# The tail of a recurrent scan: readout ahead of the early count, the last but one quad ahead of the last, deviations and column copy in other places

## The chip, the cores and the metric

One core of one Trainium2 chip. The metric is the device time of one launch in microseconds; the time before is the median of three runs. One more run was profiled, and every row of the trace is from that one.

## The reference, cut to what matters

Three layers add onto x (64 samples, 32 positions, width 128): a cross attention, a gated recurrent cell, and a mixture of 8 experts in which each token goes to one expert. The change lies where the second hands over to the third.

```python
# recurrent cell, step t of 32; S is (batch, 4 blocks, 32, 32)
Sq = einsum('bnij,bj->bni', S_new, q_t)
block_out = Sq * (Sq * sigmoid(Sq))
out_t = einsum('bn,bnd->bd', sm, block_out)
...
x = x + stack(out_t) @ W_out.T
# experts
h = layernorm(x)
expert_idx = argmax(softmax(h @ Wr))
p_max = max(softmax(h @ Wr))
x = x + p_max * (gelu(h @ W1[expert_idx] + b1) @ W2[expert_idx] + b2)
```

## The kernel before

x stands as 128 features by 2048 tokens, token number t * 64 + sample. The scan runs the 32 positions in order. DVE carries the state; POOL multiplies the new state by the query (QP, L1041) and TensorE sums it: the readout of a position is 16 products with the identity, in two halves of 8 (each product shows in the profile as two MATMUL records). ACT copies the sum out (`sq_out`).

Four positions make a quad of 256 tokens (NQ = 8 quads). For each quad TensorE, ACT and POOL do a fixed series, one piece per step of the scan and two quads behind it: `quad_sum` (identity products that bring the readouts together), `sum_out` on ACT (sigmoid and square), the weighting on POOL, or for the last quad on DVE (L1433, L1438), `quad_halves`, `halves_out`, `quad_out` (product with W_out), the adding to x, `quad_centre` (the product that takes the mean away), `end_centre_out` (copy and square), and eight narrow products for the router's logits and the variance (`quad_logits`, `end_logits`), which `logits_out` copies. The last two quads, a = 6 and b = 7, don't fit into the steps and are finished behind the scan, in an order written out by hand for each engine.

Behind it tokens are sorted by expert. They are 16 chunks of 128 tokens; the first ten, EARLY, are routed while the last quads are finished, the other six, LATE, afterwards. For either part: DVE's `choose` finds the best expert; `count_chunks` on TensorE sums each expert's tokens per chunk into a column (bank 0) and the ranks within a chunk; DVE's `column_out` copies the column to SBUF; `prefix_chunks` adds it up over chunks; DVE turns that into a slot for each token (`to_slots`). ACT's `deviations` takes the square root of the variances, `scale_logits` on DVE inverts it and scales the logits, ACT takes exp, `weights` sums. `token_rows(c)` transposes 4 chunks of the centred x and of x to token-major form in two banks; DVE (`rows_out`, c = 0 and 1) or ACT (`scaled_row`, `x_rows`, c = 2 and 3) writes them to SBUF. POOL then scatters each chunk's rows (128 of 258 words) to DRAM by slot, 16 indirect DMAs on its queue in order (L1077), and SP loads the sorted rows back in 23 tiles (L315). A tile's products run on TensorE at L682 (hidden) and L692 (result).

SP also loads all W1 (L305) once the state's buffer is free, and all W2 (L308) over `xc` and `xn`, once all four `token_rows` are done (tx_mm at 4) and the last logits are made (r_mm at 1).

Each engine works through its own list in order; a semaphore wait holds all that follows it. ACT's functions need a table, and a load stands automatically ahead of an activation whose table is not in place: `af(table_of, ...)` is a dummy activation on one column that brings a table early. Square and copies need no table of their own.

The lists that the change touches are TensorE's behind the scan (L612 on for the helpers, from the readout of T - 2 to the LATE prefix), ACT's from the Sigmoid dummy (L896) to the late rows, and DVE's from the EARLY `choose` to the LATE one.

Of the kernel before, what the change touches and what calls it, by code (L numbers as in the profile page):

```python
# [14 lines left out]
T = 32  # L15
# [23 lines left out]
NQ = T // QS  # L39
EARLY = slice(0, 10)  # L40
LATE = slice(10, TOK // D)
# [22 lines left out]
def build(nc, xT, ctxT, cst_d, w1_d, w2_d, out_d, sorted_d):  # L64
# [5 lines left out]
    with ExitStack() as ctx:  # L70
# [252 lines left out]
        def _(pe):  # L323
# [187 lines left out]
            def quad_halves(q, to):  # L511
                pe.wait_ge(bo_ok, q + 1)
                for k in range(QS):
                    last = mm(to[0:G2 * N_ST, 128 + k * NB:128 + (k + 1) * NB],
                              kq[:, k, :, :].rearrange("p g i -> p (g i)"), C("sum_halves"),
                              start=True, stop=True)
                return last
# [4 lines left out]
            def quad_out(q, to, k=0, onto_x=False):  # L522
                return mm(to[:, QC], cst[0:G2 * N_ST, COL["wout"][0]:COL["wout"][1]], boT[:, k, :], start=not onto_x, stop=True)

            def quad_centre(q, to):
                return mm(to[:, QC], centre_w[:, :], x[:, bass.ds(QT * q, QT)], start=True, stop=True)

            def quad_logits(to):
                for k in range(2):
                    at = cols(k, D)  # L530
                    o = LG + k * (E + 1)
                    mm(to[:, o:o + E], xcq[:, at], C("wr"), start=True, stop=True)
                    last = mm(to[:, o + E:o + E + 1], xsq[:, at], C("mean")[:, 0:1], start=True, stop=True)
                return last
# [22 lines left out]
            def readout(t, pos, half):  # L557

                if half == 0:
                    pe.wait_ge(qp_ok, 2 * t + 2)  # L560
                    if pos >= 1:
                        pe.wait_ge(sq_sb, t)
                for m in range(16 * half, 16 * half + 16, 2):
                    last = mm(bank[3][:, 0:4 * N_ST], C("ident"),  # L564
                              QP[:, pos % 2, :, :, m:m + 2].rearrange("p g i j -> p (g i) j"),
                              start=(m == 0), stop=(m == N_ST - 2))
                if half:
                    last.then_inc(sq_mm, 1)
# [31 lines left out]
            def token_rows(c, xc_bank, x_bank):  # L600
                for k in range(4):
                    tr(xc_bank[:, k * D:(k + 1) * D], xc[:, cols(4 * c + k, D)], C("ident"))
                for k in range(4):
                    last = tr(x_bank[:, k * D:(k + 1) * D], x[:, cols(4 * c + k, D)], C("ident"))
                last.then_inc(tx_mm, 1)

            def end_logits(q, to):
                for k in range(2):
                    o = LG + k * (E + 1)
                    mm(to[:, o:o + E], xc[:, cols(2 * q + k, D)], C("wr"), start=True, stop=True)  # L610
                    last = mm(to[:, o + E:o + E + 1], xn[:, cols(2 * q + k, D)], C("mean")[:, 0:1], start=True, stop=True)
                return last  # L612
# [7 lines left out]
            def prefix_chunks(r, at):  # L620
                n = (r.stop - r.start) * E
                of_all = counts[0:n, 0:1].to_broadcast([n, 128])
                mm(bank[4][:, at:at + n], of_all, chunks_below[0:n, :, :].rearrange("p t e -> p (t e)")[:, 0:n],
                   start=False, stop=True)
                mm(bank[4][:, at + n:at + n + E], of_all, same_expert[0:n, :], start=True, stop=True).then_inc(count_mm, 1)
# [2 lines left out]
                readout(T - 2, T - 2, half)  # L628
            pe.wait_ge(st_ok, G2 * (T + 1))
            token_rows(0, bank[5], bank[6])  # L630
            pe.wait_ge(best_ok, 1)
            count_chunks(EARLY, 0)
            for half in range(2):
                readout(T - 1, T - 1, half)
            pe.wait_ge(column_sb, 1)
            prefix_chunks(EARLY, 0)
            pe.wait_ge(dlt_ok, 2 * T)
            quad_halves(a, bank[1]).then_inc(end_mm, 1)
            pe.wait_ge(slot_out, T - 7)
            pe.wait_ge(sq_sb, T)  # L640
            for k in range(2):
                last = mm(bank[2][:, QC], C("ident"), SQ2[:, k, QS * b:T, :].rearrange("p t x -> p (t x)"),
                          start=(k == 0), stop=(k == 1))
            last.then_inc(end_mm, 1)
            quad_logits(bank[7]).then_inc(end_mm, 1)
            pe.wait_ge(end_sb, 1)
            quad_halves(b, bank[1]).then_inc(end_mm, 1)
            quad_out(a, bank[3]).then_inc(end_mm, 1)
            pe.wait_ge(rows_sb, 1)
            token_rows(1, bank[5], bank[6])  # L650
            pe.wait_ge(end_sb, 4)
            quad_out(b, bank[0], 1).then_inc(end_mm, 1)
            pe.wait_ge(x2_ok, 1)
            quad_centre(a, bank[3]).then_inc(end_mm, 1)
            pe.wait_ge(x2_ok, 2)
            quad_centre(b, bank[0]).then_inc(end_mm, 1)
            pe.wait_ge(end_sb, 5)
            end_logits(a, bank[2]).then_inc(end_mm, 1)
            pe.wait_ge(end_sb, 6)
            end_logits(b, bank[1]).then_inc(r_mm, 1)  # L660
            pe.wait_ge(rows_sb, 2)
            token_rows(2, bank[5], bank[6])
            token_rows(3, bank[7], bank[3])
            pe.wait_ge(best_ok, 2)
            count_chunks(LATE, 128)
            pe.wait_ge(column_sb, 2)
            prefix_chunks(LATE, 128)
            pe.wait_ge(late_rows, 2)
            pe.wait_ge(slot_ok, 2)

# [38 lines left out]
        def _(act):  # L709
# [81 lines left out]
            def sq_out(t, pos):  # L791
                act.wait_ge(sq_mm, t + 1)
                nc.scalar.copy(SQ2[:, :, bass.ds(t, 1), :].rearrange("p k o x -> p (o x) k"),
                               bank[3][:, 0:4 * N_ST].rearrange("p (x k) -> p x k", k=2)).then_inc(sq_sb, 1)
# [17 lines left out]
            def halves_out(frm, k=0):  # L812
                return nc.scalar.copy(boT[:, k, :], frm[0:G2 * N_ST, QC])

            def logits_out(q, frm):
                return nc.scalar.copy(lgv[:, bass.ds(2 * q, 2), :].rearrange("p k e -> p (k e)"), frm[:, LG:LG + 2 * (E + 1)])
# [61 lines left out]
            def end_centre_out(q, frm):  # L878
                nc.scalar.copy(xc[:, q * QT:(q + 1) * QT], frm[:, QC])
                return af(xn[:, q * QT:(q + 1) * QT], frm[:, QC], ACT.Square)  # L880
# [13 lines left out]
            act.wait_ge(rt, 3)  # L894
            af(eexp[:, EARLY, :], elog[:, EARLY, :], ACT.Exp).then_inc(rt_exp, 1)
            af(table_of[:, :], C("eps"), ACT.Sigmoid)  # L896
            sq_out(T - 1, T - 1)
            act.wait_ge(end_mm, 1)
            halves_out(bank[1]).then_inc(end_sb, 1)
            act.wait_ge(end_mm, 2)  # L900
            sum_out(b, bank[2]).then_inc(end_sb, 1)
            act.wait_ge(end_mm, 3)
            logits_out(a - 1, bank[7]).then_inc(end_sb, 1)
            act.wait_ge(end_mm, 4)
            halves_out(bank[1], 1).then_inc(end_sb, 1)
            act.wait_ge(end_mm, 7)
            end_centre_out(a, bank[3]).then_inc(end_sb, 1)
            act.wait_ge(end_mm, 8)
            end_centre_out(b, bank[0]).then_inc(end_sb, 1)
            act.wait_ge(end_mm, 9)  # L910
            logits_out(a, bank[2]).then_inc(end_sb, 1)
            act.wait_ge(r_mm, 1)
            logits_out(b, bank[1]).then_inc(end_sb, 1)
            act.wait_ge(rstd_ok, 1)
            act.wait_ge(tx_mm, 3)
            for k in range(8, EARLY.stop):
                scaled_row(k, bank[5], k - 8)
            x_rows(2, bank[6]).then_inc(late_rows, 1)
            act.wait_ge(end_sb, 8)
            deviations(LATE)  # L920
            act.wait_ge(rt, 6)
            af(eexp[:, LATE, :], elog[:, LATE, :], ACT.Exp).then_inc(rt_exp, 1)
            act.wait_ge(rstd_ok, 2)
# [180 lines left out]
        def _(dve):  # L1104
# [288 lines left out]
                v.tensor_copy(tok_row[:, k, D:2 * D], bank[6][:, :].rearrange("p (k d) -> p k d", k=4)).then_inc(rows_sb, 1)  # L1393

            def add_output(q, frm, part):
                dve.wait_ge(end_mm, 4 + part)
                at = slice(q * QT, (q + 1) * QT)
                v.tensor_tensor(x[:, at], x[:, at], frm[:, QC], ALU.add).then_inc(x2_ok, 1)

# [7 lines left out]
            def to_slots(r, from_zero):  # L1407
# [5 lines left out]
            choose(EARLY)  # L1413
            v.tensor_copy(tok_row[:, :, 2 * D:2 * D + 1], C("tok_no").unsqueeze(2)).then_inc(row_ok, 1)
            scale_logits(EARLY, 1)
            column_out(EARLY, 1)
            rows_out(0)
            weights(EARLY, 1)

            earlier, totals = prefix(EARLY, 0)  # L1420
# [7 lines left out]
            link(v.tensor_tensor(epos[:, EARLY, :], earlier, tbase[:, :].unsqueeze(1).to_broadcast([128, n, E]), ALU.add))  # L1428
            to_slots(EARLY, epos[:, EARLY, :])

            q = slice(T - QS, T)
            dve.wait_ge(end_sb, 2)
            v.tensor_tensor(kq[:, :, :, :].rearrange("p t g i -> p (t g) i"), kq[:, :, :, :].rearrange("p t g i -> p (t g) i"),  # L1433
# [2 lines left out]
            dve.wait_ge(own_sq, 1)  # L1436
            dve.wait_ge(bo_ok, NQ - 1)
            v.tensor_tensor(kq[:, :, :, :], kq[:, :, :, :], BT[:, q, :, :], ALU.mult).then_inc(bo_ok, 1)  # L1438

            add_output(NQ - 2, bank[3], 1)  # L1440
            add_output(NQ - 1, bank[0], 2)
            rows_out(1)

            v.tensor_tensor(next_free[:, :], tbase[:, :], totals, ALU.add).then_inc(link_ok, 1)
            v.scalar_tensor_tensor(room[:, :], tiles[:, :], float(D), totals, ALU.mult, ALU.subtract).then_inc(link_ok, 1)
# [11 lines left out]
            link(v.scalar_tensor_tensor(tile_ex[:, :].unsqueeze(2), ecmp2[:, :, E - 1:E], -float(E), tile_ex[:, :].unsqueeze(2), ALU.mult,  # L1457
                                        ALU.add))

            dve.wait_ge(end_sb, 8)  # L1460
            choose(LATE)
            scale_logits(LATE, 2)
            column_out(LATE, 2)
            earlier, totals = prefix(LATE, 128)
            n = TT - LATE.start
            dve.wait_ge(count_mm, 2)
# [139 lines left out]
```

## Time and profile before

| | us |
|---|---|
| median of three runs | 743.85 |
| lowest, highest | 743.26, 745.35 |
| the profiled execution | 742.58 |
| its span, first to last instruction | 740.5 |
| TensorE busy in the span | 649.8 (88%) |
| DVE busy | 578.6 (78%) |
| ACT busy | 428.2 (58%) |
| POOL busy | 522.3 (71%) |

The shares are means over stages of quite different kinds: attention to about 285, the scan to 640, the tail to 684, the expert tiles to the end. TensorE's granted clock is 0.968 over the span; one is 2.4 GHz, 0.50 is 1.2 GHz. In a row of the trace a matrix product of 32-bit numbers shows as two MATMUL records, and a line number is that of the helper in which the instruction stands: L564 readout, L602 and L604 `token_rows`, L617 and L618 `count_chunks`, L623 and L625 `prefix_chunks`, L514 `quad_halves`, L642 the quad sum of b, L523 `quad_out`, L526 `quad_centre`, L532 and L533 `quad_logits`, L610 and L611 `end_logits`.

### The profile page before, as it was taken

The numbers are of one execution on the slowest core, as the hardware profiler recorded it, in microseconds if no ns is written. First come the engines' busy times: TensorE is split into PE (matmuls) and PEld (weight loads), VectorE is DVE, ScalarE is ACT, GpSimd is POOL, SyncE is SP. The second block draws the span as 40 slices with busy tenths as digits, with TensorE's granted clock in tenths as the row PEclk, the third lists the DMA queues.
The fourth block names the chain that finished last, engine by engine and source line by source line (L and its number), as shares of the span: only waits on it lengthen the run. The fifth ranks groups of instructions, "written<-read, shape, count | busy, mean of one in ns | idle before, by whom it ended". The sixth has DMA issues, their size and how long they took to land.

```text
span 740.5 us, 17180 instructions
## 1 busy us (share of the span) xinstructions
PE 649.8 (88%) x5725; PEld 531.7 (72%) x5725; DVE 578.6 (78%) x1003; ACT 428.2 (58%) x1102; POOL 522.3 (71%) x428
## 2 busy tenths in 40 slices
PE   7799999999999979777888889898998888890996
PEld 5377777776777757447877888787888788870996
DVE  2577777777777754899999999999999999743674
ACT  3387777777777735654454544556445555532664
POOL 1187877787778740658888898988888888643344
PEclk9799999999999999999999999999999999975899
DMA  9122233222233294000000000000000000225331
GB/s 181 28 55 54 51 54 53 54 52 53 53 54 53 54 158 82 1 0 1 1 1 1 1 2 1 1 0 0 0 0 0 0 0 0 96 76 199 81 96 44
DMA packets 44557, 31.30 MB, mean 42 GB/s; under 512 B 14400, under 2 KB 42624, under 8 KB 44144
## 3 DMA queue, kind: packets, MB, share of 16 engines
q1 hardware_dynamic: 43024, 27.29, 18.1%
q0 software_dynamic: 1504, 3.62, 1.4%
q8 instruction: 18, 0.29, 0.2%
q14 instruction: 11, 0.09, 0.0%
HBM read 22.70 MB, written 8.20 MB: 42 GB/s over the span
## 4 chain that ended last, share of the span: by engine, by line
PE 43%; DVE 37%; issue 13%; DVEq 2%; POOL 2%; ACT 1%; DMA 1%; POOLq 0%; SPq 0%; ACTq 0%
DVE P L1304 10%; DVE pair L1321 9%; DVE pair L1330 8%; PE bank L415 7%; PE pair L404 6%; PE bank L392 5%; PE bank L431 5%; PE bank L376 4%; PE bank L433 4%; DVE S L1311 3%; DVE dlt L1316 2%; PE pair L477 2%; DVEq L1502 1%; PE bank L682 1%; PE bank L380 1%
## 5 line engine op out<-in xcount | busy, mean ns | idle before, releaser
L498 PE MATMUL bank<-P,cst 128*128 128x128 f32 x1024 | 145.2, 286 | 45.8 <-DVE P L1304 45.8
L498 PEld LDWEIGHTS bank<-P,cst 128*128 128x128 f32 x1024 | 124.2, 191 | 63.1 <-DVE P L1304 60.1
L1032 POOL TENSOR_TENSOR A<-S,now 128x1024 f32<-128x1024 f32 x64 | 122.3, 1912 | 55.4 <-DVE S L1311 36.7
L1041 POOL TENSOR_TENSOR QP<-S,now 128x1024 f32<-128x1024 f32 x64 | 150.1, 2365 | 1.3 <-PE bank L564 0.8
L738 ACT ACTIVATE rowf<-pair,nmx 128x257 f32<-128x257 f32 x256 | 118.0, 474 | 25.6 <-DVE nmx L1138 25.6
L970 POOL TENSOR_TENSOR rowf<-rowf,rinv 128x1028 f32<-128x1028 f32 x64 | 121.6, 1900 | 2.4 <-DVE rinv L1154 2.4
L564 PE MATMUL bank<-QP,cst 128*128 128x128 f32 x1024 | 121.8, 275 | 0.1
L805 ACT ACTIVATE pair<-pair 128x1024 f32<-128x1024 f32 x64 | 64.5, 1008 | 97.5 <-DVE pair L1330 95.0
L1138 DVE TENSOR_REDUCE nmx<-pair 128x2 f32<-128x514 f32 x128 | 82.7, 688 | 48.6 <-PE pair L404 48.6
L564 PEld LDWEIGHTS bank<-QP,cst 128*128 128x128 f32 x1024 | 119.0, 191 | 0.5 <-issue 0.5
L1311 DVE SCALAR_TENSOR_TENSOR S<-pair,wown,SP 128x1024 f32<-128x1024 f32 x64 | 82.0, 1281 | 2.9 <-ACT pair L805 1.1
L1321 DVE TENSOR_TENSOR pair<-dlt,bank 128x1024 f32<-128x1024 f32 x64 | 78.7, 1229 | 2.2
L1330 DVE TENSOR_TENSOR pair<-pair,A 128x1024 f32<-128x1024 f32 x64 | 78.5, 1227 | 1.1
L1304 DVE TENSOR_TENSOR P<-S,bank 128x1024 f32<-128x1024 f32 x64 | 77.6, 1212 | 0.1
L851 ACT ACTIVATE SP<-S,omw 128x1024 f32<-128x1024 f32 x64 | 72.2, 1153 | 3.7 <-DVE S L1311 3.3
L415 PE MATMUL bank<-cst,rowf 128*128 128x128 f32 x512 | 66.8, 273 | 1.3 <-POOL rowf L970 1.1
L979 POOL TENSOR_TENSOR pv<-vlast,rowf 128x128 f32<-128x128 f32 x64 | 26.0, 406 | 50.7 <-PE bank L433 42.5
L415 PEld LDWEIGHTS bank<-cst,rowf 128*128 128x128 f32 x512 | 58.2, 142 | 1.8 <-POOL rowf L970 1.3
L731 ACT ACTIVATE Ksb<-bank,cst 128x257 f32<-128x257 f32 x64 | 30.5, 476 | 38.2 <-PE bank L376 38.2
L738 ACT ACTIVATION_READ_ACCUMULATOR rowf<-pair,nmx 128x1 f32 x256 | 51.9, 203 | 0.0
L392 PEld LDWEIGHTS bank<-cst,ctxr 128*128 128x128 f32 x256 | 34.3, 195 | 20.6 <-ACT Ksb L731 19.0
L404 PE MATMUL pair<-Ksb,qbd 32*128 32x257 f32 x512 | 46.9, 436 | 1.8 <-ACT Ksb L731 1.2
(237 smaller groups left out, 1078.8 us busy)
## 6 DMA issues: line engine op xcount, KB each, us to landing
ctxr<-in_ctxT_dram SPq DMA_DIRECT2D x64, 129.0 KB, 2.8
vlast<-sorted_dram SPq DMA_DIRECT2D x64, 64.0 KB, 2.9
sorted_in<-sorted_dram SPq DMA_DIRECT2D x23, 129.0 KB, 2.1
sorted_dram<-cst SPq DMA_DIRECT2D x2, 1472.0 KB, 16.3
S<-in_w_dram SPq DMA_DIRECT2D x1, 2048.0 KB, 8.2
xcn<-in_w_dram SPq DMA_DIRECT2D x1, 2048.0 KB, 8.3
out_dram<-cst SPq DMA_DIRECT2D x1, 1472.0 KB, 15.0
cst<-in_cst_dram SPq DMA_DIRECT2D x1, 1343.0 KB, 12.3
```

What stands on the lines that cost most here:

```text
L404: last = mm(bank[4 + g][:, 0:S_CTX], qbd[r, pos % 2, :, :], Ksb[r, pos % 2, :], start=True, stop=True)
L415: last = tr(bank[half][:, k * 128:(k + 1) * 128], P[:, pos % 4, 2 * half + g, c * KCH:(c + 1) * KCH], C("ident"))
L498: last = mm(part, C("minus"), P1[:, g, :, m:m + 4], start=(m == 0), stop=(m == N_ST - 4))
L564: last = mm(bank[3][:, 0:4 * N_ST], C("ident"), QP[:, pos % 2, :, :, m:m + 2].rearrange("p g i j -> p (g i) j"), start=(m == 0), stop=(m = ...
L738: last = af(P[:, pos % 4, g, :], bank[4 + g][:, 0:S_CTX], ACT.Exp, bias=nmx[:, pos % 2, g:g + 1], accum_out=rsum[:, pos % 2, g:g + 1])
L970: pool.tensor_tensor(P[:, pos % 4, :, :], P[:, pos % 4, :, :], rinv[:, pos % 2, :].unsqueeze(2).to_broadcast([128, NG, S_CTX]), ALU.mult). ...
L1032: pool.tensor_tensor(A[:, g, :, :], S[:, pos % 2, g, :, :], now[:, pos % 2, g, :].unsqueeze(2).to_broadcast([128, N_ST, N_ST]), ALU.mult). ...
L1041: pool.tensor_tensor(QP[:, pos % 2, g, :, :], S[:, (pos + 1) % 2, g, :, :], now[:, pos % 2, 2:3, :].to_broadcast([128, N_ST, N_ST]), ALU.m ...
L1304: v.tensor_tensor(P1[:, g, :, :], S[:, pos % 2, g, :, :], key_rows(pos, g), ALU.mult).then_inc(p1_ok, 1)
L1311: v.scalar_tensor_tensor(flat(S[:, (pos + 1) % 2, g, :, :]), pair[g][:, :, :].rearrange("p a f -> p (a f)"), wown[:, bass.ds(t, 1), g], fl ...
L1321: v.tensor_tensor(pair[g][:, :, :].rearrange("p a (i j) -> p (a i) j", j=N_ST), dlt[:, g, :].unsqueeze(2).to_broadcast([128, N_ST, N_ST]), ...
L1330: v.tensor_tensor(psg, psg, A[:, g, :, :], ALU.add).then_inc(arg_ok, 1)
```

## The change

No operation of the computation goes or comes, but for one dummy activation. TensorE: the first half of the last readout goes ahead of the wait for `best_ok` and the early count; quad a's halves follow the count at once; the second half of the readout stands behind the early prefix; quad a's output goes to bank 7 ahead of the quad sum of b, and its centring ahead of the logits of quad 5 (which go to bank 0); quad b's output stands in bank 3; the last token rows (`token_rows(3)`) stand behind the late prefix. ACT: the copy of quad a's halves goes ahead of the last `sq_out`; `end_centre_out(a)` goes ahead of two copies; a dummy Sqrt activation is put behind the copy of b's halves; `deviations(LATE)` goes ahead of chunks 8 to 11. DVE: the early column is copied behind `rows_out(0)`, the late one ahead of `scale_logits`; the adding of a stands ahead of b's weighting; the adding of b and `rows_out(1)` stand behind the arithmetic for the tiles.

```diff
             token_rows(0, bank[5], bank[6])
+            readout(T - 1, T - 1, 0)
             pe.wait_ge(best_ok, 1)
             count_chunks(EARLY, 0)
-            for half in range(2):
-                readout(T - 1, T - 1, half)
+            pe.wait_ge(dlt_ok, 2 * T)
+            quad_halves(a, bank[1]).then_inc(end_mm, 1)
             pe.wait_ge(column_sb, 1)
             prefix_chunks(EARLY, 0)
-            pe.wait_ge(dlt_ok, 2 * T)
-            quad_halves(a, bank[1]).then_inc(end_mm, 1)
+            readout(T - 1, T - 1, 1)
+            pe.wait_ge(end_sb, 1)
+            quad_out(a, bank[7]).then_inc(end_mm, 1)
             pe.wait_ge(slot_out, T - 7)
             pe.wait_ge(sq_sb, T)
...
             last.then_inc(end_mm, 1)
-            quad_logits(bank[7]).then_inc(end_mm, 1)
-            pe.wait_ge(end_sb, 1)
+            pe.wait_ge(x2_ok, 1)
+            quad_centre(a, bank[7]).then_inc(end_mm, 1)
+            quad_logits(bank[0]).then_inc(end_mm, 1)
             quad_halves(b, bank[1]).then_inc(end_mm, 1)
-            quad_out(a, bank[3]).then_inc(end_mm, 1)
             pe.wait_ge(rows_sb, 1)
             token_rows(1, bank[5], bank[6])
-            pe.wait_ge(end_sb, 4)
-            quad_out(b, bank[0], 1).then_inc(end_mm, 1)
-            pe.wait_ge(x2_ok, 1)
-            quad_centre(a, bank[3]).then_inc(end_mm, 1)
+            pe.wait_ge(end_sb, 5)
+            quad_out(b, bank[3], 1).then_inc(end_mm, 1)
             pe.wait_ge(x2_ok, 2)
-            quad_centre(b, bank[0]).then_inc(end_mm, 1)
-            pe.wait_ge(end_sb, 5)
-            end_logits(a, bank[2]).then_inc(end_mm, 1)
+            quad_centre(b, bank[3]).then_inc(end_mm, 1)
+            pe.wait_ge(end_sb, 3)
+            end_logits(a, bank[7]).then_inc(end_mm, 1)
             pe.wait_ge(end_sb, 6)
             end_logits(b, bank[1]).then_inc(r_mm, 1)
             pe.wait_ge(rows_sb, 2)
             token_rows(2, bank[5], bank[6])
-            token_rows(3, bank[7], bank[3])
             pe.wait_ge(best_ok, 2)
             count_chunks(LATE, 128)
             pe.wait_ge(column_sb, 2)
             prefix_chunks(LATE, 128)
+            pe.wait_ge(end_sb, 7)
+            token_rows(3, bank[7], bank[3])
...
             af(table_of[:, :], C("eps"), ACT.Sigmoid)
-            sq_out(T - 1, T - 1)
             act.wait_ge(end_mm, 1)
             halves_out(bank[1]).then_inc(end_sb, 1)
-            act.wait_ge(end_mm, 2)
+            sq_out(T - 1, T - 1)
+            act.wait_ge(end_mm, 3)
             sum_out(b, bank[2]).then_inc(end_sb, 1)
-            act.wait_ge(end_mm, 3)
-            logits_out(a - 1, bank[7]).then_inc(end_sb, 1)
             act.wait_ge(end_mm, 4)
+            end_centre_out(a, bank[7]).then_inc(end_sb, 1)
+            act.wait_ge(end_mm, 5)
+            logits_out(a - 1, bank[0]).then_inc(end_sb, 1)
+            act.wait_ge(end_mm, 6)
             halves_out(bank[1], 1).then_inc(end_sb, 1)
-            act.wait_ge(end_mm, 7)
-            end_centre_out(a, bank[3]).then_inc(end_sb, 1)
+            af(table_of[:, :], C("eps"), ACT.Sqrt)
             act.wait_ge(end_mm, 8)
-            end_centre_out(b, bank[0]).then_inc(end_sb, 1)
+            end_centre_out(b, bank[3]).then_inc(end_sb, 1)
             act.wait_ge(end_mm, 9)
-            logits_out(a, bank[2]).then_inc(end_sb, 1)
+            logits_out(a, bank[7]).then_inc(end_sb, 1)
             act.wait_ge(r_mm, 1)
             logits_out(b, bank[1]).then_inc(end_sb, 1)
+            act.wait_ge(end_sb, 8)
+            deviations(LATE)
             act.wait_ge(rstd_ok, 1)
...
             x_rows(2, bank[6]).then_inc(late_rows, 1)
-            act.wait_ge(end_sb, 8)
-            deviations(LATE)
             act.wait_ge(rt, 6)
...
             def add_output(q, frm, part):
-                dve.wait_ge(end_mm, 4 + part)
+                dve.wait_ge(end_mm, 2 if part == 1 else 7)
...
             scale_logits(EARLY, 1)
+            rows_out(0)
             column_out(EARLY, 1)
-            rows_out(0)
             weights(EARLY, 1)
...
             to_slots(EARLY, epos[:, EARLY, :])
+            add_output(NQ - 2, bank[7], 1)
             q = slice(T - QS, T)
             dve.wait_ge(end_sb, 2)
...
-            add_output(NQ - 2, bank[3], 1)
-            add_output(NQ - 1, bank[0], 2)
-            rows_out(1)
...
+            add_output(NQ - 1, bank[3], 2)
+            rows_out(1)
             dve.wait_ge(end_sb, 8)
             choose(LATE)
+            column_out(LATE, 2)
             scale_logits(LATE, 2)
-            column_out(LATE, 2)
```

## Rows read from the trace of the kernel before

**Rows 1.** Chain of waits, 643 to 682 (start us, us, what).

```profile
643.62 0.30 PE bank L617 x2
...
644.21 5.24 PE bank L564 x32
...
649.80 0.61 PE bank L514 x8
650.41 1.07 PE bank L642 x4
...
653.88 0.62 PE bank L523 x2
...
655.84 1.15 PE bank L523 x2
656.99 2.00 PE bank L526 x4
...
662.46 0.95 PE pair L602 x4
...
665.49 1.28 ACT L883
...
667.61 0.07 DVE counts L1381
...
668.37 0.17 DVE over L1467
...
672.46 1.07 POOL sorted_dram L1077
...
679.01 2.63 DMA sorted_dram<-rowf,slotu
```

**Rows 2.** Timeline of DVE, 639 to 664 (start, us, instruction, [idle before <- releaser]).

```profile
639.80 2.37 DVE L1363 TENSOR_TENSOR eeq<-lgv,emax 128x80 f32<-128x80 f32 x1
...
644.09 0.68 DVE L1391 TENSOR_TENSOR rowf<-pair,rstd 128x512 f32<-128x512 f32 x1
...
657.03 0.42 DVE L1398 TENSOR_TENSOR x<-x,bank 128x256 f32<-128x256 f32 x1 [2.06 <-PE bank L523]
...
660.05 0.19 DVE L1457 SCALAR_TENSOR_TENSOR tile_ex<-ecmp,tile_ex 128x23 f32<-128x23 f32 x1
...
663.85 0.21 DVE L1367 TENSOR_TENSOR eeq<-eeq,efirst 128x48 f32<-128x48 f32 x1
```

**Rows 3.** Timeline of POOL, the last QP product and the first scatter.

```profile
639.70 2.36 POOL L1041 TENSOR_TENSOR QP<-S,now 128x1024 f32<-128x1024 f32 x1 [0.51 <-DVE S L1311]
...
652.92 1.20 POOL L1077 DMA_INDIRECT sorted_dram<-rowf,slotu  x1 [9.45 <-DVE slotu L1410]
```

**Rows 4.** Timeline of TensorE, the readout of position 30.

```profile
637.24 3.83 PE L564 MATMUL bank<-QP,cst 128*128 128x128 f32 x32
```

**Rows 5.** Windows (stretch, us, busy PE, PEld, DVE, ACT, POOL (records), clock, DMA share, GB/s).

```profile
642.00:644.05 2.05, 0.43 (x5) 0.43 (x5) 1.85 (x9) 0.80 (x1) 1.39 (x3) 1.00 0.55 112
...
652.30:655.05 2.75, 1.82 (x16) 1.45 (x17) 1.17 (x3) 0.53 (x2) 1.83 (x2) 1.00 0.13 48
655.05:662.40 7.35, 7.35 (x28) 5.57 (x27) 3.08 (x11) 1.49 (x5) 5.14 (x6) 0.50 0.26 90
```

**Rows 6.** Timeline of ACT, the scalings of chunks 10 to 15.

```profile
668.55 1.64 ACT L886 ACTIVATE rowf<-pair,rstd 128x128 f32<-128x128 f32 x6
```

**Rows 7.** DMA issues: W2's load; scatters of 665 to 668.5; of 672 to 680 (count, us to landing).

```profile
xcn<-in_w_dram SPq DMA_DIRECT2D x1, 2048.0 KB, 8.3
...
sorted_dram<-rowf,slotu POOLq DMA_INDIRECT x2, 7.5
...
sorted_dram<-rowf,slotu POOLq DMA_INDIRECT x6, 2.6
```

**Rows 8.** Chain of waits, the hidden products of the first and a late tile.

```profile
684.92 1.80 PE bank L682 x8
...
723.61 1.16 PE bank L682 x8
```

## The prediction, as made before the change was run

> **What bounds the kernel now.** I read the chain of waits first, then the windows of the granted clock, then the timelines of TensorE, DVE, ACT and POOL, and last the DMA issues. All times are microseconds from the start of the span. The edit lies between 640 and 673; the scan before it and the expert tiles behind it are untouched.
>
> In the chain the reader is to see that this tail is one string of dependent pieces, most of them on TensorE: readout, last quad sum, two outputs, two centrings, the narrow logit products, four groups of token rows, then ACT's table load, DVE's slot arithmetic, six scatters, one DMA landing [rows 1]. What counts is when the first late scatter starts (672.46); from there to the end nothing is edited. Two things inflate the string. First, TensorE idles before the early count: DVE's comparison L1363 takes 2.37 [rows 2] beside POOL's last QP product, which ends at 642.06 [rows 3]. Second, the clock: TensorE was busy 0.43 of the 2.05 us before the readout [rows 5], which then took 5.24 for its 32 records [rows 1], where 32 of the same took 3.83 at full clock [rows 4]; it was busy 1.82 of the 2.75 us before 655.05 and ran at a granted clock of 0.50 (1.2 of 2.4 GHz) in the 7.35 us behind that [rows 5].
>
> **Part by part**, at full clock unless I say otherwise.
>
> 1. *First half of the readout ahead of the count.* It needs both QP halves, there at 642.06 [rows 3], and lasts 3.83 / 2 = 1.9 [rows 4]: 642.1 to 644.0. The count then starts at 644.0, not 643.62 [rows 1]; it takes 0.3.
>
> 2. *Quad a's halves, and the column copied behind the token rows.* Eight records, 0.6 [rows 1], to 644.9. The prefix needs the column, and DVE now makes two 0.68 copies from 644.09 first [rows 2], so it comes at 645.4: a new wait of 0.5 on TensorE, uncovered. Queued behind it are the second half of the readout and all the rest. The prefix takes 0.35 (the gap between the readout's end at 649.45 and 649.80, [rows 1]), to 645.8 in place of 649.8. The early slots come 4.0 sooner, and POOL's first scatter at 648.9, not 652.92 [rows 3].
>
> 3. *Second half, output a, quad sum.* 1.9, 0.6 and 1.07 [rows 1, 4]: the sum ends at 649.4, against 651.48. Of these 2.1 us about 1.4 is the clock. Here I assume that it holds: the 1.7 us pause in front of the early fall is now filled but for some 0.7. Output a costs 0.6 here and is gone later. Its adding on DVE (0.42, [rows 2]) fits ahead of the wait for the last square.
>
> 4. *To the halves of b.* From the sum's end to theirs it took 2.40 (651.48 to 653.88, [rows 1]), through ACT and DVE; the same now, to 651.8. Quad a's centring (0.5, half of one of two that took 2.00 at half clock) and eight records of logits (0.87 at full clock, a quarter of the 3.47 us that sixteen took at half clock from 658.99 to 662.46, [rows 1]) lie inside those 2.40 and cost nothing. Take that cover away (half clock) and they cost 2.7 against some 1.75 of pause, 1.0 too much.
>
> 5. *To the last logits.* Behind 653.88 came output a 0.62, rows 1.33, output b 1.15, two centrings 2.00, logits 3.47: 8.58. Now: rows 1.0 (half of twice 0.95), output b 0.6, the add on DVE and its hops 0.5, one centring 0.5, logits 1.75 [rows 1, 2]: 4.4, ending at 656.2 instead of 662.46. The add is a new wait: everything behind the centring of b waits for it, where formerly a's centring stood between. DVE reaches it after small operations that formerly ran from about 658.6 (the add from 657.03 and two copies) to 660.24, 1.6 us [rows 2]; from the end of b's square products at 651.0 they last to 652.6, before output b is there at 653.4, so DVE waits for TensorE and not the other way.
>
> 6. *From the last logits to the late slots.* Before: 3.03 to the table load, then 2.88 to L1467 at 668.37 [rows 1]: 5.9. Now the deviations need no load, since the table comes in ACT's pause, and wait for no token rows. What is late next is DVE's choice, over 1.6 after the logits (664.06 against 662.46, [rows 1, 2]): 657.8. Token rows 2 (1.0 at full, 1.9 at half clock) are hidden by it. Count 0.3, copy 0.15 and prefix 0.7 follow (667.61 to 668.37 for the last two, [rows 1]): L1467 at 659.0, against 668.37.
>
> 7. *Who starts the late scatters.* Three engines come in together. DVE: 4.09 from L1467 to the scatter [rows 1], 663.1. POOL: token rows 1 leave DVE at 655.1 (the add at 653.9, then the two copies), and scatters that start 1.31 apart (679.01 less 672.46, over 5, [rows 1]) put the first late one, seventh from there, at 655.4 + 6 × 1.31 = 663.2. So POOL's queue is a floor: with everything else earlier still, no more than these 9.2 can come. ACT: token rows 2 are there at 657.2, then 1.1 for chunks 8 and 9 and the copy (formerly 664.36, twice 0.95 after 662.46, to 665.49, [rows 1]), the exp table 1.28 and 0.25 make 659.9; token rows 3, now behind the prefix, are there at 660.9 if that stretch has half clock; six scalings 1.64 [rows 6] and a copy of 0.5: 663.0. So the scatter starts at about 663.2: 9.2 sooner.
>
> ACT's table load takes 1.28 and its user starts at once (L883, [rows 1]). The Trainium skill (ScalarE: Activation LUTs, What ACT_TABLE_LOAD costs) adds a drain of some 1.4 us to each switch; by that ACT would have its exp at 661.3 and the sum would be 8.8, not 9.2. The row decides here.
>
> The sum: 2.1 (step 3) + 4.2 (step 5) + 3.1 (step 6) less 0.2 for step 7 is 9.2. The profiled execution took 742.58, 2.08 over its span of 740.5; it would take 733.4. The median of the runs, 743.85, is 1.27 above it, so I take 743.85 - 9.2 = 734.7.
>
> Bounds of what the trace does not show. The clock of the second half: at full clock 9.2; at half from 651.7 on, steps 5 and 6 cost 1.0 + 0.55 + 0.5 + 1.75 + 0.5 more, and the start comes 4.1 to 4.3 later, a gain of 5. I take full clock to the logits, the nearer row being the readout's own (3.83), with pauses of 0.5 left. Scatters beside a weight load: between nothing and the 4.9 us below.
>
> **The rivals.**
>
> *The clock falls in the second half.* For: it fell behind a stretch with a pause of 1 us and many narrow products [rows 5], and the second half still has both. Against: the wide sum, centring and output now follow each other closely, with pauses of half that length. Gain 5, 738.8.
>
> *The scatters meet the weight load.* W2's load waits on SP's queue for the last token rows, now moved behind the prefix: it is issued at 660.9 and lands 8.3 later [rows 7], at 669.2, with the late scatters from 663.2 beside it. The first tile, near 675.7, doesn't wait for it. For: the two scatters issued beside it took 7.5 us to land, the six clear of it 2.6 [rows 7]. Against: the last scatter is issued at 669.8, when the load has landed, and what has piled up (six of 129 KB, 128 rows of 258 words, against 2048 KB) should be gone by then. If the last takes 7.5 as well, 4.9 is lost; if POOL can't go on issuing until the load has landed, the late scatters start at 669.2, only 3.3 sooner: 740.5. The Trainium skill (DMA: Bandwidth & Descriptors, on arbitration) has each engine alternate between queues packet by packet; by that nothing stalls. The 7.5 speaks against it.
>
> *Both together.* At half clock the load is issued at 664.9 and lands at 673.2; scatters from there end at 682.4, where they ended at 681.64: no change, 744.6. A change that does nothing is this case.
>
> *Slower: the clock in the expert tiles.* Place: the 23 tiles. At half clock the hidden products of one took 1.80, at full 1.16 [rows 8]; with the result products as much again, 1.3 a tile. Were it to stay low for seven tiles more than before, the 9.2 would be gone; nine make 746.4. Against: the pause of TensorE ahead of them is not longer than before (some 16 us, from 668.4 to 684.9, [rows 1, 8]; now 661 to 676).
>
> **How the numbers follow.** Forecast 0.52, clock 0.26, weight load 0.14, both 0.04, slower 0.04. A measurement of this kernel can tell about 0.3% (2.2 us) from no change; the first three cases are all faster by more: 0.92, 0.04, 0.04. The range takes in the first two and the milder end of the third. Its low end is 733.0: the early pause that is filled may also remove what put the median 1.27 over the profiled execution, and 0.4 more. Its high end is 739.7: half clock, with 0.9 lost at a scatter.
>
> **What would show it.** In the profile of the changed kernel: readout products from 642.1, clock at 1.00 between 644.8 and 648.2; a TensorE pause of about 0.5 before L1423's counterpart; quad sum's end near 649.4; last logits near 656.2; a Sqrt load around 652 with nobody waiting; no load between the last logits and the deviations; first late scatter at 663 with POOL busy until then; last landing near 672.4. I am wrong if the clock is 0.50 before 655, if the late scatters land over 4 us after issue, or if late rows come more than 1 us after the slots.

## The result, and the profile after

The changed kernel takes 738.94 us (median of 6, 737.06 to 740.84) against 743.28 (6 runs, 739.99 to 745.35): ratio 0.9943 with a 95% interval of 0.9915 to 0.9972, which is 4.2 us less, and by the interval anything from 2.1 to 6.3. Timed again below it has 0.9912 (0.9876 to 0.9948). I had forecast 9.2 us. The direction held, the size did not.

The profiled execution took 737.06, its span is 735.1; before, 742.58 and 740.5. To compare tails I measure all times from the start of the early comparison (L1363 before, L1365 now), which stood at 639.80 and stands at 642.03: 2.2 us later, with nothing edited ahead of it. "Tail" is from here on the time from that start to the first late scatter. The edit moves line numbers by one or two: L644 is now the quad sum of b, and what I call L1467 below, DVE's first operation on the late slots, is L1469 here. Chain of waits of the changed kernel (start, us, what):

```profile
648.26 1.89 PE bank L564 x16
650.16 0.62 PE pair L523 x2
650.78 1.07 PE bank L644 x4
...
653.51 0.68 PE bank L514 x8
...
655.95 0.43 DVE x L1400
...
656.42 0.70 PE bank L526 x2
...
658.71 0.23 PE bank L611 x2
...
660.24 0.22 DVE eeq L1369
...
660.51 0.32 PE bank L617 x2
660.83 0.59 PE pair L618 x2
661.42 0.59 PE pair L623 x2
662.01 0.36 PE pair L625 x2
662.37 1.04 PE pair L602 x4
663.41 0.87 PE bank L604 x4
...
664.37 1.66 ACT rowf L887 x6
666.03 0.49 ACT rowf L890
...
666.54 0.04 POOLq L1095
666.58 0.73 issue
667.31 0.97 POOL sorted_dram L1079
```

The quad sum ends 9.8 after the early comparison (651.85) where it ended 11.7 after it [rows 1]; the last logits at 16.9 instead of 22.7; the first late scatter at 25.3 instead of 32.7: 7.4 us. The chain ends differently: before, the slots came last (L1467, [rows 1]); now the rows of chunks 10 to 15 on ACT do, and those wait for token rows 3. Windows (stretch, us, busy PE, PEld, DVE, ACT, POOL, clock, DMA share, GB/s), as in [rows 5]:

```profile
644.20:646.30 2.10, 1.95 (x18) 1.95 (x18) 1.90 (x9) 0.83 (x1) 1.43 (x3) 1.00 0.61 125
...
657.10:659.50 2.40, 2.40 (x24) 2.35 (x23) 0.77 (x3) 1.31 (x5) 1.35 (x2) 1.00 0.22 79
659.55:664.35 4.80, 4.19 (x19) 3.30 (x17) 2.96 (x18) 2.63 (x5) 3.58 (x5) 0.50 0.27 96
```

TensorE now works through the stretch in which it had been idle, its clock holds to the last logits, and it falls (to 0.50, 1.2 GHz) for the late count, the prefix and token rows 3. DMA issues, W2's load, then all six late scatters, then the last three of them (us to landing, the median where there are several):

```profile
xcn<-in_w_dram SPq DMA_DIRECT2D x1, 2048.0 KB, 9.7
...
sorted_dram<-rowf,slotu POOLq DMA_INDIRECT x6, 4.7
...
sorted_dram<-rowf,slotu POOLq DMA_INDIRECT x3, 3.4
```

The load is slower than the 8.3 of [rows 7], and so are the late scatters beside it: in order they took 6.0, 5.4, 5.1, 4.3, 3.4 and 2.8 to land, where the median was 2.6 before. But the tiles wait for the last landing, and the last scatter took 2.8: from the first late scatter (667.31) to SP's first tile load (676.45) it takes 9.1, as before (9.2).

### The profile page after: what moved, and what is told of

Same layout as the page of the kernel before. It is cut to its first block and busy times, and to the rows that moved or that the text cites. A ratio compares the mean times of both kernels' runs of the same rounds, so it can differ in the third digit from the quotient of the medians.

```text
span 735.1 us, 17180 instructions
## 1 busy us (share of the span) xinstructions
PE 646.9 (88%) x5725; PEld 529.0 (72%) x5725; DVE 578.9 (79%) x1003; ACT 428.7 (58%) x1103; POOL 522.8 (71%) x428
## 5 line engine op out<-in xcount | busy, mean ns | idle before, releaser
L564 PEld LDWEIGHTS bank<-QP,cst 128*128 128x128 f32 x1024 | 117.4, 188 | 0.9 <-issue 0.5
```

The source lines that it names most:

```text
L564: last = mm(bank[3][:, 0:4 * N_ST], C("ident"), QP[:, pos % 2, :, :, m:m + 2].rearrange("p g i j -> p (g i) j"), start=(m == 0), stop=(m = ...
```

## The experiments

The table collects all profiles, one execution each: times from the start of the early comparison, worked out from the timelines. "Falls at" is where the granted clock goes to 0.50 for the first and, if it rose again before the late scatters, the second time. The ratio is to the kernel before, run beside it, over all runs and not only the profiled one.

| kernel | quad sum ends | last logits end | L1467 | first late scatter | falls at | ratio (95%) |
|---|---|---|---|---|---|---|
| before | 11.7 | 22.7 | 28.6 | 32.7 | 5.0, 15.3 | |
| before_again | 11.7 | 22.7 | 28.6 | 32.7 | 5.0, 15.2 | 0.9995 (0.9967 to 1.0022) |
| before_third | 10.1 | 18.1 | 23.5 | 27.6 | 19.2 | |
| before_fourth | 11.7 | 23.2 | 29.5 | 33.6 | 4.5, 14.7 | |
| after | 9.8 | 16.9 | 20.4 | 25.3 | 17.6 | 0.9943 (0.9915 to 0.9972) |
| after_again | 9.8 | 16.9 | 20.4 | 25.3 | 18.1 | 0.9912 (0.9876 to 0.9948) |
| after_third | 9.8 | 16.9 | 20.1 | 25.0 | 19.0 | |
| half_alone | 8.6 | 16.6 | 21.6 | 25.7 | 22.6 | 0.9967 (0.9937 to 0.9997) |
| late_alone | 11.7 | 20.3 | 23.9 | 28.8 | 5.3, 18.9 | 0.9983 (0.9948 to 1.0018) |
| before_busy | 10.1 | 18.1 | 23.3 | 27.4 | 22.7 | 0.9940 (0.9905 to 0.9975) |
| after_busy | 9.8 | 16.9 | 19.7 | 23.75 | 22.1 | 0.9889 (0.9847 to 0.9931) |
| after_busy_again | 9.8 | 16.9 | 19.6 | 23.74 | 22.1 | 0.9901 (0.9866 to 0.9936) |
| rows3_first | 9.8 | 17.5 | 22.9 | 27.0 | 16.1 | 0.9879 (0.9835 to 0.9922) |
| dev_late | 9.8 | 16.9 | 21.1 | 25.2 | 18.6 | 0.9926 (0.9894 to 0.9958) |

**Both kernels again.** No edit.

> The kernel before, unchanged, once more. The profile of the change shows its tail (start of the EARLY comparison to the first late scatter) 7.4 us shorter than before (25.3 against 32.7), but everything ahead of the tail 2.2 us later. Theory CLOCK: what lies ahead of the tail differs from one execution to the next, whatever the kernel, by single falls of the granted clock; then the scan (first state product to the EARLY comparison) takes anything from 330.0 to about 331.5 here too, and the tail is 32.7 give or take 2 with where the clock falls. Theory UPSTREAM: the change makes the scan slower; then this run has 330.0 again. Ratio 1.000 within 0.003 under both.

> The changed kernel, unchanged, once more. CLOCK: the tail is 25.3 within 0.5 if the clock holds to the late count, and 2 to 4 us longer if it falls sooner; the scan may be 330.0 as well as 331.5; ratio 0.991 to 0.995. UPSTREAM: the scan is 331.4 again, the tail 25.3. TAIL VARIES (rival to both): the order is good for 7.4 only at a lucky phase of the clock and the tail here is 27 or more.

The scan (first state product to the early comparison) took 330.1 in before_again and 332.4 in after_again, 330.0 and 331.5 in the first pair. That alone would also suit UPSTREAM, but dev_late below, the changed kernel but for ACT's order, has 330.0 again, and the fourth profile of the kernel before has 332.3. What goes with it is the clock: over all 14 profiles, of either order, the scan takes 330.0 to 330.2 where the granted clock never falls in it (four), 330.9 to 331.5 where it falls once (eight), and 332.3 or 332.4 where it falls twice (two). In the profile of the change it falls once, and this is the window:

```profile
321.70:325.10 3.40, 3.18 (x15) 3.18 (x16) 2.73 (x4) 2.70 (x4) 1.92 (x2) 0.50 0.00 0
```

So the 1.4 us in the scan are not the change's. The tail of the changed kernel repeats to 0.01 us.

**The kernel before, twice more, and the changed one a third time.** No edit.

> The kernel before, unchanged, for one more profile of its tail. Two profiles had the same tail, 32.7 from the EARLY comparison to the first late scatter, with falls of the clock at 5.0 and 15.2 in it; the same order with the clock held had 27.4. The mean of 53 runs of before lies 5.6 over that of 13 of the changed kernel, whose tail was 25.3 twice: so the mean tail of before should be near 31. Theory PLACE OF THE FALLS: where the falls lie differs between executions, and this tail is anything from 27.4 to 33, by the number of TensorE pieces at half clock. Rival FIXED: the tail is 32.7 whatever the execution, and what is missing in the medians is chance ahead of the tail.

> The same as the run ahead of it, for a fourth profile: PLACE OF THE FALLS has at least one of the two under 32, FIXED has 32.7 in both.

> The changed kernel, unchanged, for a third profile of its tail: 25.3 if the clock falls at 17 to 18 after the EARLY comparison as in the first two; if it falls by 16 or sooner, 26.5 to 28; if not before the late rows, 23.8 as with the three products in the pauses.

PLACE OF THE FALLS: the tails are 27.6 and 33.6, the second 0.6 above the span that this theory had given. Windows of before_third: the pause ahead of the early count, the readout behind it, and the stretch from the halves of b to token rows 3; then the pause at the same place in the first profile of before; then the readout in the chain of before_third, and the same line in that of before_fourth:

```profile
644.60:646.30 1.70, 0.14 (x2) 0.14 (x3) 1.59 (x7) 0.73 (x1) 1.33 (x3) 1.00 0.81 154
646.80:650.70 3.90, 3.90 (x37) 3.88 (x36) 1.47 (x4) 1.92 (x4) 0.00 (x0) 1.00 0.96 410
...
655.10:662.30 7.20, 7.04 (x48) 5.59 (x46) 4.66 (x18) 2.56 (x10) 5.43 (x6) 0.95 0.31 109
```

```profile
642.05:643.75 1.70, 0.13 (x2) 0.13 (x2) 1.60 (x7) 0.75 (x1) 1.34 (x3) 1.00 0.64 125
```

```profile
646.75 3.63 PE bank L564 x32
```

```profile
649.93 5.25 PE bank L564 x32
```

One and the same program, with the same pause of TensorE, keeps its clock behind that pause in one execution (739.3 us in all) and loses it in three (748.4 in the slowest). Mean of four tails before: 31.6 (27.6 to 33.6); of three after: 25.2 (25.0 to 25.3), 6.5 less.

**The pauses filled, in both orders.**

> The kernel before with three products that nobody reads, put into two pauses of TensorE: 1.6 us ahead of the early count, 0.8 us ahead of the halves of b. Everything that the output needs stays in the old order. Theory CLOCK: a good part of what the change gave in the profile is the clock that it holds (1.4 us in the readout, some 4.8 from the quad output to token rows 3), not work moved away; then this old order has a tail (EARLY comparison to first late scatter) of 26.5 to 28 instead of 32.7, with no fall before the late count. Theory ORDER: the 7.4 us are work moved away from the path; then the tail is 31 or more even if the clock holds.

```diff
             token_rows(0, bank[5], bank[6])
+            fill(bank[7], 512, 384)
             pe.wait_ge(best_ok, 1)
...
+            fill(bank[3], 448)
             pe.wait_ge(end_sb, 1)
             quad_halves(b, bank[1]).then_inc(end_mm, 1)
```

`fill(to, *widths)` multiplies the identity by so many columns of x into a free bank, and nothing reads it. Windows, from the fill to the count and from the halves of b to token rows 3:

```profile
643.30:646.60 3.30, 3.12 (x20) 2.02 (x18) 3.10 (x9) 1.68 (x2) 2.61 (x3) 1.00 0.34 79
...
654.20:660.30 6.10, 5.93 (x41) 4.35 (x42) 3.49 (x12) 1.78 (x6) 4.70 (x5) 1.00 0.25 87
```

CLOCK: the old order, with only unread work added, has 27.4 and a ratio of 0.9940, within the interval of the whole change's. Of the 7.4 us of the profile pair 5.2 (32.66 less 27.42) are therefore to be had by the clock alone. That the tail is 27.4 to 27.6 at a held clock, two profiles show (this one and before_third, without any fill). That the fill is what holds it, one profile could not show, since one of four held without it; the 12 timings speak for it, as they are faster by 0.25% at least with nothing added but unread work.

> The changed kernel with three products that nobody reads in its three pauses of 0.45 to 0.58 us (ahead of the halves of b, ahead of the centring of b, ahead of the late count). CLOCK: the clock holds over the late count and token rows 3, which took 1.9 and 1.95 at half clock; at full clock about 1.1 and 1.0, so late rows come 1.7 sooner and the first late scatter meets POOL's own floor: tail 23.5 to 23.9 instead of 25.3. Rival: the fall there comes from the narrow logit products, not from the pauses; then the tail stays at 25.3, or 25.5 with the products in the way.

> The changed kernel with the three unread products in its pauses, timed once more, as the version to carry on: tail 23.75 in its first profile, ratio 0.989. Expected: tail 23.8 to 25.3, ratio 0.987 to 0.991. If the first ratio was luck ahead of the tail, it comes to 0.993 or more, like the first timing of the changed kernel.

```diff
             quad_logits(bank[0]).then_inc(end_mm, 1)
+            fill(bank[3], 224)
...
             quad_out(b, bank[3], 1).then_inc(end_mm, 1)
+            fill(bank[2], 256)
...
             token_rows(2, bank[5], bank[6])
+            fill(bank[2], 256)
```

Timeline of TensorE in after_busy_again, the late count, prefix and token rows 3:

```profile
657.92 0.25 PE L617 MATMUL bank<-cst,eeq 128*48 128x1 f32 x2 [0.22 <-DVE eeq L1376]
658.10 0.42 PE L618 MATMUL pair<-eeq,cst 128*128 128x48 f32 x2
658.45 0.42 PE L623 MATMUL pair<-chunks_below,counts 48*128 48x48 f32 x2
658.71 0.35 PE L625 MATMUL pair<-same_expert,counts 48*128 48x8 f32 x2
658.99 0.66 PE L602 MATMUL pair<-cst,xcn 128*128 128x128 f32 x4
659.48 0.60 PE L604 MATMUL bank<-cst,x 128*128 128x128 f32 x4
```

From the count to the end of token rows 3 it takes 2.2 (660.08 less 657.92), in the changed kernel 3.8. The tail is 23.75 in both profiles, 1.2 to 1.5 under the changed kernel's: as expected. This is the best tail of all, better than both kernels'. The two ratios lie on the good side of the changed kernel's two, but the intervals overlap, so by the runs alone it isn't shown to beat that one.

Against before_busy it gives what the order is worth when the clock holds in both: 27.42 less 23.75, 3.7 us, and the two ratios, 0.9940 and 0.9889, lie 3.8 us apart, though their intervals overlap. Here, too, the three engines of the prediction's step 7 come in together: in after_busy ACT's rows end at 666.90, DVE's slots and weights at 667.00, POOL's last early scatter at 667.17, and the late one starts at 667.78. The price shows behind that: from the first late scatter to the first tile load 10.1 and 9.4 instead of 9.1. The six scatters start as close together as before; it is the last one's landing, nearer to W2's load, that took 3.58 and 2.88 instead of 2.76. Chains of after_busy and after_busy_again:

```profile
674.25 3.58 DMA sorted_dram<-rowf,slotu
```

```profile
669.65 2.88 DMA sorted_dram<-rowf,slotu
```

**One part alone.**

> The kernel before with one part of the change alone: the first half of the last readout ahead of the early count. My prediction's steps: 1.5 us of pause filled, and the clock held in the second half of the readout, which is worth up to 1.4 more: first scatter 1.5 to 2.9 us after fewer us from the EARLY comparison than 13.1 (so 10.2 to 11.6), tail 32.7 to 29.8 or 31.2. Rival: the pause filled here comes back as a later fall of the clock, and the tail stays at 32 or more.

```diff
+            readout(T - 1, T - 1, 0)
             pe.wait_ge(best_ok, 1)
             count_chunks(EARLY, 0)
-            for half in range(2):
-                readout(T - 1, T - 1, half)
+            readout(T - 1, T - 1, 1)
```

The tail is 25.7, under both expectations, since the clock held to 22.6 here, through the whole second half as well. Against before_busy and before_third, the old order at a held clock, it is 1.7 to 1.9 less: this is what moving the half takes off the path. The ratio of 0.9967 gives about 2.5 us on the mean, which leaves room for some clock.

> The kernel before with the late part alone: Sqrt table early, LATE deviations at once, column copied ahead of the scaling, token rows 3 behind the late prefix. Prediction's step 6: 3.1 us less from the last logits to the first of the late slot operations; less what token rows 3 hold back on ACT behind the prefix (step 7). If late rows bind: from the last logits to the first late scatter 10.0 in before, here 8.4 to 8.9 with the clock at half; if the slots bind, 6.9. So the tail is 31.1 or 29.6.

```diff
-            token_rows(3, bank[7], bank[3])
...
             prefix_chunks(LATE, 128)
+            token_rows(3, bank[7], bank[3])
...
             halves_out(bank[1], 1).then_inc(end_sb, 1)
+            af(table_of[:, :], C("eps"), ACT.Sqrt)
...
             logits_out(b, bank[1]).then_inc(end_sb, 1)
+            act.wait_ge(end_sb, 8)
+            deviations(LATE)
...
             x_rows(2, bank[6]).then_inc(late_rows, 1)
-            act.wait_ge(end_sb, 8)
-            deviations(LATE)
...
             choose(LATE)
+            column_out(LATE, 2)
             scale_logits(LATE, 2)
-            column_out(LATE, 2)
```

From the last logits to L1467 3.65 instead of 5.90; from there to the scatter 4.90 instead of 4.09. The late rows bind, at 8.55 from the last logits, as the first of the two expectations has it. Its 28.8 in all also holds a clock that fell later than in the first profile of before (18.9 for 15.3). The ratio doesn't tell it from no change. Three moves are in it (deviations, token rows 3, column copy), so the 2.25 us gained between the last logits and L1467 belong to all three together; rows3_first and dev_late undo two of them singly.

**One part undone.**

> The changed kernel with token rows 3 put back ahead of the late count, as before the change. In the changed kernel the late rows (ACT) end 0.8 us after the late slots' last operation on DVE, and ACT waited 1.6 for token rows 3. Theory ROWS BIND: here ACT has them 3 us sooner, ends its rows at 22.9 after the EARLY comparison, the count comes 0.5 later, the slots end at 24.2; the first late scatter at 24.9 instead of 25.3, and W2's load is issued 3 us sooner. Rival: the products ahead of the count cost the slots the full 1.0 or 2.0 us, and the tail is 25.5 to 26.5.

```diff
             token_rows(2, bank[5], bank[6])
+            pe.wait_ge(end_sb, 7)
+            token_rows(3, bank[7], bank[3])
...
             prefix_chunks(LATE, 128)
-            pe.wait_ge(end_sb, 7)
-            token_rows(3, bank[7], bank[3])
```

The clock fell at 16.1 here. Timeline of TensorE:

```profile
661.44 1.09 PE L602 MATMUL pair<-cst,xcn 128*128 128x128 f32 x4
662.33 1.06 PE L604 MATMUL pair<-cst,x 128*128 128x128 f32 x4
663.18 1.06 PE L602 MATMUL pair<-cst,xcn 128*128 128x128 f32 x4
664.04 1.06 PE L604 MATMUL bank<-cst,x 128*128 128x128 f32 x4
665.03 0.32 PE L617 MATMUL bank<-cst,eeq 128*48 128x1 f32 x2
```

At half clock the rival holds, and by more than it said (27.0, for 25.5 to 26.5): the count waits 3.6 us behind token rows 2 and 3, of which 1.9 are token rows 3, and L1467 comes 5.35 after the last logits, not 3.49. The last logits, too, end 0.6 later (17.5), with a clock that fell sooner. Its ratio, though, 0.9879, is the best of all, over an interval that includes the changed kernel's second, 0.9912; and the profiled execution was the slowest of its six (740.87, the others 733.5 to 737.0), so its tail doesn't speak for them. Which place of token rows 3 is better on the mean stays open.

> The changed kernel with the LATE deviations back behind the rows of chunks 8 to 11, and no dummy Sqrt ahead. ACT then loads the Sqrt table at 19.2 after the EARLY comparison, the deviations end at 20.8, DVE's scaling at 21.3 (the first late slot operation stood at 20.4), the exp table is loaded behind that, 1.6 later than now. Prediction's step 6 makes this part worth what it takes off the path: 0.9 us by the slots, up to 1.6 by ACT's late rows. Expected tail 26.2 to 26.9 instead of 25.3. By the table's whole price, 1.28 for the load and as much for a drain, it would be 27.9 or more.

```diff
-            af(table_of[:, :], C("eps"), ACT.Sqrt)
...
-            act.wait_ge(end_sb, 8)
-            deviations(LATE)
             act.wait_ge(rstd_ok, 1)
...
             x_rows(2, bank[6]).then_inc(late_rows, 1)
+            act.wait_ge(end_sb, 8)
+            deviations(LATE)
```

Timeline of ACT:

```profile
659.39 1.28 ACT L884 ACT_TABLE_LOAD   x1
660.68 0.30 ACT L884 ACTIVATE std<-lgv,cst 128x6 f32<-128x6 f32 x1
661.00 1.28 ACT L923 ACT_TABLE_LOAD   x1
662.30 0.24 ACT L923 ACTIVATE eexp<-elog 128x48 f32<-128x48 f32 x1
662.61 1.66 ACT L887 ACTIVATE rowf<-pair,rstd 128x128 f32<-128x128 f32 x6
```

The tail is 25.2, neither of the two expectations. L1467 is 0.7 late, but the first late scatter is not, as it waits for ACT's rows, and those wait for token rows 3 (over at 662.52 here) with or without the two table loads ahead of them. At this clock, the part "deviations sooner" is worth nothing.

## Why the prediction was wrong in size

**What held.** The early part is right to 0.2 us up to the quad sum. By the prediction the first half of the readout starts 2.3 after the early comparison, the prefix 5.6, the quad sum ends 9.6 and the last logits 16.4; measured 2.3 (644.35), 5.6 (647.65), 9.8 and 16.9. The new waits are where they were put (0.3 at the prefix, 0.6 at the centring of b). Of the rival of the scatters beside W2's load the sign came and the price did not: four of the six late scatters took over 4 us to land, which I had named as a sign of being wrong, but the last took 2.8, and it is 9.1 to the tile load, as before. The rival of a falling clock came in part, from the late count on. The one on the expert tiles did not come: from the first tile load to the end 58.65, before 58.84.

**What failed, first: the clock terms, taken at full price at both ends.** I read one profiled execution, in whose tail the clock fell twice, and counted some 4.5 us of clock in the 9.2: 1.4 in step 3, and in step 5 about 3.1 (0.3 of the token rows, 0.6 of output b, 0.5 of a centring, 1.7 of the logits). I took all of it off the median, as if every execution of the kernel before had those falls and the changed one had none up to the prefix. For that pair of extremes the sum is nearly right: 32.66 with both falls less 23.75 with the clock held (after_busy) is 8.9. Neither end is always there. Before, four profiles have 27.6, 32.7, 32.7 and 33.6, in the mean 1.0 under the one that I read. After, the clock fell 17.6 to 19.0 behind the early comparison in all three, and their mean is 1.4 over 23.75. That leaves 6.5. Against the shortest tail of before, the change takes off 2.3 to 2.6; against the longest, over 8. My terms for the clock had bounds for the changed kernel and none for the kernel before. The Trainium skill (TensorE: Matmul & The Clock Gate, What's actually happening) says that the monitor behind the clock runs freely and does not start anew with the kernel, so that where a change of clock lands differs from run to run; the four profiles agree. By that rule the same term should have stood at a share of its price.

The two timings give 4.2 us (2.1 to 6.3) and 6.6 (3.9 to 9.2). The second fits the 6.5 of the tails. Why the first is 2.3 lower is not shown; medians of six runs also hold what lies ahead of the tail, where the scan alone differs by up to 2.4 us between executions.

**Second, steps 6 and 7,** where the 1.4 of the changed kernel sit: its tail is 25.3 for a forecast of 23.4, 1.9 us. L1467 comes at 20.4, not 19.2: 0.5 from small excesses up to the last logits (the centring of b took 0.70, I had 0.5), the rest the count and prefix at half clock, 1.9 where I put 1.15. Token rows 3, which I had placed at half clock but right behind a prefix at full, end at 22.3, not 21.1. And the last of three waits is followed by 0.73 us until the scatter, where I took the 0.3 between scatters. With the clock held (after_busy) the tail is 23.75, close to the 23.4 of the prediction: so the clock is this term's error, too, but for 0.4, and most of that is POOL's, 0.61 us from its last early scatter to its first late one where I took 0.3.

**Third, what stood ahead.** I said that the execution would take 733.4. It took 737.06, 3.7 more: 1.8 of that are the tail (7.4 less instead of 9.2), and 2.2 lie ahead of it (0.8 until the first state product, 1.4 in the scan, with one fall of the clock in it); behind it 0.4 came back. What made the 0.8 is not shown; nothing is edited there.

Step 6 put the gain from the last logits to L1467 at 3.1, for deviations that need no load and wait for no token rows; it is 2.4 (5.90 to 3.49). Undoing the deviations alone costs that path 0.7 (dev_late), putting token rows 3 back costs it 1.9 at half clock (rows3_first): by these two the larger part is the place of token rows 3. And the 0.7 are worth nothing at the scatter; I had written that the three engines come in together, and did not draw from it that a gain on one of them is worth nothing.

The drain of some 1.4 us that the Trainium skill (ScalarE: Activation LUTs, What ACT_TABLE_LOAD costs) adds to a table load doesn't show: in dev_late the deviations start 0.01 behind the load, and so does the dummy in the changed kernel.

## What to carry to other kernels

Where TensorE works near the edge of losing its clock, a single profile is one draw: read several executions of the kernel before, and put the clock's share of any term at the part of executions in which it falls, for the new kernel as for the old. Filling a pause of TensorE can be worth more than the pause: here unread products in two pauses gave a tail 5.2 us shorter than the one with both falls. Try them first, for they show how much of a reordering's gain is clock. When several engines arrive at a join within 1 us of each other, cost an edit by the last of them alone.

## What was not expected of the hardware

- Behind one pause of TensorE, 0.13 to 0.14 us busy in 1.70, the clock stayed at 1.00 in one execution of a program and fell in three others; 32 records then took 3.63 or 5.25.
- In the scan, some 330 us long, each fall of the clock goes with about 1.1 us more: 330.0 to 330.2 with none, 330.9 to 331.5 with one, 332.3 to 332.4 with two, over 14 profiles.
- Beside W2's load the late scatters took up to 6.0 us to land instead of 2.6, and the time to the first tile load did not grow by it (9.1 for 9.2), as the last one issued took 2.8.
- The early comparison on DVE, 80 elements a lane, took 2.36 to 2.37 beside POOL's product of the state in both kernels' profiles; the late one, of 48 elements with no such product beside it, 0.21.
- On POOL, 0.73 us passed between the last of three waits and the indirect DMA, in both kernels; behind a single wait or another DMA 0.3.
